# A decoder layer with a selective scan: VectorE makes the next step's dBu ahead of this step's scan

## The chip, the cores and the metric

The kernel runs on one core of a Trainium2 chip. The metric is device time in microseconds (us), as the median of three runs. A separate execution was profiled; its trace is what the rows below come from.

## What is computed

The reference is one decoder layer over x of 4 rows x 512 tokens x 512 features (float32), in three parts with a layer norm behind each: multi-query attention, a selective state-space scan (Mamba) over a second input, and a second attention with a routed mixture of experts. The change touches the scan alone:

```python
def step(state, inp):
    d, b, c, u = inp
    dA = jnp.exp(d[..., None] * A)
    state = state * dA + (d * u)[..., None] * b[:, None, :]
    y = jnp.einsum('bdn,bn->bd', state, c)
    return (state, y)
_, ys = jax.lax.scan(step, state0, (dt_t, B_t, C_t, u_t))
y = jnp.moveaxis(ys, 0, 2)
y = y + D[None, :, None] * x
y = y * silu(z)
```

There are 512 inner features and 16 states. For each pair of (128 features, state) the recurrence over the 512 tokens is one line of length 512 in each of 128 partitions.

## The kernel before

The work of a row of x is a long program for five engines that runs four times, the rows overlapping: while the second attention and the router of row r run, the scan of row r+1 is worked in between. First comes row 0's own start (projections, then its first attention with all of its scan), then three rounds of a loop (second attention of row r, router, first attention of row r+1), then the second attention of row 3, and last the experts, which are not touched.

The scan of a row has STEPS = 64 steps, i = 16c + n, for 4 chunks c of 128 features and 16 states n. Five queues take part in step i, each in its own `slot(i)`:

- SyncE (L340, L352) loads bcr[i % 3], which holds B and C of state n for all tokens, broadcast over 128 partitions (512 KB from memory). The ring has RING = 3 places. The load of step i+3 is issued when hc of step i is done, since hc is the last reader of that place.
- ScalarE (L830) makes dA = exp(dt * A), two steps ahead, in a ring of 4.
- VectorE (L1135) makes dBu = du * B (L1142, two buffers) and then the scan st = st * dA + dBu over the tokens (L1147, three buffers). The scan waits by semaphore for its own engine's dBu (dbu_ok).
- GpSimd, POOL in the profile (L1429), makes hc = st * C (L1437, four buffers), when the scan is done and PE has used the old hc.
- TensorE, PE in the profile (L484), adds hc into a PSUM bank with an identity matmul (L492), three steps behind.

All queues run in the order in which they are written. The places of the slots are laid down by hand. In row 0, `unit_steps` (L93) gives two steps to each of the 32 units of the first attention: VectorE does `slot(2u)`, `slot(2u+1)`, then `top1(u+2)`, which takes the maxima of a later unit's scores (L1167) and their negative multiple (L1168). In the other rows 44 of the 64 steps lie in the second attention: two per head from head 2 on (`head_slot`, L83) and four between groups of four heads (`gap_slot`, L88); the 20 left lie in the first attention, at most one per unit. In a head, VectorE's order (L1313 to L1330) is: maxima of the next head's scores, slot, `scaled` of the head before (L1297, its output to attnT), `sums` (L1303, 1/den), slot. In some slots VectorE does more behind the scan: steps toward the next chunk's dt (`absolute`, `fold`, `inputs`: L1112, L1122, L1127, L1128) and the last sum of the chunk before (`finish`, L1133).

The names of semaphores that matter: bc_in (a row of bcr has landed), dbu_ok, scan_ok and dug_ok (VectorE's own dBu, scan, and du of a chunk), dA_ok, hc_ok, ya_ps (PE has added hc).

```python
sp.dma_start(bcr[:, i % RING]..., wide(bc_dram[r1, i % NS:i % NS + 1, :], 0, P)).then_inc(bc_in[i % RING], 16)
if i is not None and ahead and i + RING < STEPS:
    wait1(hc_ok, i + 1)
    rows_of(i + RING)
```

Of the kernel before, what the change touches and what calls it, by code (L numbers as in the profile page):

```python
# [37 lines left out]
DC, DI, NS, RK, TAPS = 256, 512, 16, 16, 4  # L38
# [16 lines left out]
RING, AHEAD, HRING, LAG = 3, 4, 4, 3  # L55
STEPS = NS * NC
# [62 lines left out]
def build(nc, a, out):  # L119
# [3 lines left out]
    with sems, ctx:  # L123
# [5 lines left out]
        def signal(name, per, primed=False):  # L129
            signals[name] = Signal(row_sems.enter_context(nc.semaphore(name)), per, primed)  # L130
            return signals[name]

        def sem(name):
            return sems.enter_context(nc.semaphore(name))
# [17 lines left out]
        def rb(name, shape, dt=F32):  # L152
            return rows.enter_context(nc.sbuf_tensor(name, shape, dt))
# [36 lines left out]
        uc, du = rb("uc", [P, NC, T]), rb("du", [P, NC, T])  # L190
        xdbl, dtv = rb("xdbl", [XR, T]), rb("dtv", [P, 2, T])
        zb, fb = rb("zb", [P, T]), rb("fb", [P, 2, T])
        bcr = rb("bcr", [P, RING, 2, T])
        dA = rb("dA", [P, AHEAD, T])
        dBu = rb("dBu", [P, 2, T])
# [26 lines left out]
        bc_in = [sem(f"bc_in{i}") for i in range(RING)]  # L222
# [24 lines left out]
        dbu_ok, scan_ok, y_fin = signal("dbu_ok", STEPS), signal("scan_ok", STEPS), signal("y_fin", NC)  # L247
        dug_ok, hc_ok = signal("dug_ok", NC), signal("hc_ok", STEPS)
# [19 lines left out]
        def waits(engine, base):  # L268


            def wait(s, k):
                value = base[s.per] + k if k else base[s.per]
                if not (isinstance(value, int) and value <= 0):
                    engine.wait_ge(s.handle, value)

            def wait1(s, k):
                value = base[s.per] + (s.per + k)
                if not (isinstance(value, int) and value <= 0):
                    engine.wait_ge(s.handle, value)

            return wait, wait1
# [3 lines left out]
        def fixed(r):  # L285
            return {per: r * per for per in PERS}

        def counted(engine, b):
            return {per: engine.snap(b * per) for per in PERS}
# [18 lines left out]
        def uses(ring, i):  # L308

            return i // ring + 1  # L310

        def per_row(ring, i):
            return len(range(i % ring, STEPS, ring))
# [767 lines left out]
        def _(v):  # L1081
            tt, ts, stt = nc.vector.tensor_tensor, nc.vector.tensor_scalar, nc.vector.scalar_tensor_tensor
            copy = nc.vector.tensor_copy

            def stepper(s, wait):
                def step(instruction):
                    s.by(instruction)
                    wait(s, s.n)
                return step

            def mixer(wait, wait1, r):
                step = stepper(vsm, wait1)

                def taps(c):
                    if c < 2:
                        if c == 0:
                            wait(ygT_ps, NT)
                        wait(scan_ok, STEPS)
                        step(nc.vector.memset(xpad[:, c % 2, 0:TAPS - 1], 0.0))
                    wait1(xpad_in, c + 1)  # L1100
                    step(ts(uc[:, c, :], xpad[:, c % 2, 0:T], convw[:, c, 0:1], convb[:, c:c + 1], ALU.mult, ALU.add))
                    for j in range(1, TAPS):
                        ins = stt(uc[:, c, :], xpad[:, c % 2, j:j + T], convw[:, c, j:j + 1], uc[:, c, :], ALU.mult, ALU.add)
                        if j < TAPS - 1:
                            step(ins)
                    xc_ok.by(ins)

                def absolute(c):
                    if c:
                        wait1(dug_ok, c)  # L1110
                    wait1(dtp_out, c + 1)
                    abs_ok.by(stt(zb[:], du[:, c, :], -1.0, du[:, c, :], ALU.mult, ALU.max))  # L1112

                def fold(c, k):

                    q = dtv[:, c % 2, :]
                    wait1(factor_ok, NF * c + k + 1)
                    if k:
                        wait1(fold_ok, NF * c + k)
                    elif c >= 2:  # L1120
                        wait1(dA_ok, NS * (c - 1))
                    fold_ok.by(stt(q, fb[:, k % 2, :], FACTORS[k][1], q if k else zb[:], ALU.add, ALU.mult))  # L1122

                def inputs(c):
                    q = dtv[:, c % 2, :]
                    wait1(fold_ok, NF * (c + 1))
                    step(stt(q, du[:, c, :], 0.0, q, ALU.max, ALU.add))  # L1127
                    dug_ok.by(tt(du[:, c, :], q, uc[:, c, :], ALU.mult))  # L1128

                def finish(c):  # L1130
                    wait1(ya_ps, NS * (c + 1))
                    wait1(dug_ok, c + 1)
                    y_fin.by(stt(uc[:, c, :], uc[:, c, :], dskip[:, c:c + 1], ps[:, 7, :], ALU.mult, ALU.add))  # L1133

                def slot(i):  # L1135
                    if i is None:
                        return
                    c, n = divmod(i, NS)
                    if n == 0:
                        wait1(dug_ok, c + 1)  # L1140
                    v.wait_ge(bc_in[i % RING], r * (16 * per_row(RING, i)) + 16 * uses(RING, i))
                    dbu_ok.by(tt(dBu[:, i % 2, :], du[:, c, :], bcr[:, i % RING, 0, :], ALU.mult))  # L1142
                    wait1(dA_ok, i + 1)
                    wait1(dbu_ok, i + 1)
                    if i >= RING:
                        wait1(hc_ok, i - RING + 1)
                    scan_ok.by(nc.vector.tensor_tensor_scan(st[:, i % RING, :], dA[:, i % AHEAD, :], dBu[:, i % 2, :], 0.0,  # L1147
                                                            ALU.mult, ALU.add))
                    if n == 0 and c + 1 < NC:
                        absolute(c + 1)  # L1150
                    if c + 1 < NC:
                        if 3 <= n < 3 + NF:
                            fold(c + 1, n - 3)
                        if n == 3 + NF:
                            inputs(c + 1)
                    if n == LAG and c:
                        finish(c - 1)

                return taps, absolute, fold, inputs, finish, slot
# [78 lines left out]
            def second_attention(wait, wait1, r, ahead):  # L1238
                step = stepper(vs2, wait)
                taps, absolute, fold, inputs, finish, slot = mixer(wait, wait1, r + 1)  # L1240

                def rotate(src, t, cos, sin):
# [151 lines left out]
            restart()  # L1394
            wait, wait1 = waits(v, fixed(-1))
            taps, absolute, fold, inputs, finish, slot = mixer(wait, wait1, 0)
            for c in range(NC):
                taps(c)
# [6 lines left out]
            with v.Fori(0, B - 1) as b:  # L1405
                restart()
                wait, wait1 = waits(v, counted(v, b))
                second_attention(wait, wait1, b, True)
                taps, absolute, fold, inputs, finish, slot = mixer(wait, wait1, b + 1)
                first_attention(wait, wait1, b + 1, lambda u: unit_steps(u, True), slot, finish)  # L1410
            restart()
            wait, wait1 = waits(v, fixed(B - 1))
# [526 lines left out]
```

## Time and profile before

| | us |
|---|---|
| median of three runs | 2547.83 (2545.32 to 2551.07) |
| the profiled execution's own time | 2543.69 |
| its span in the trace | 2541.9 |
| VectorE busy in the span | 1436.7 (57%) |
| TensorE busy in the span | 2189.8 (86%) |
| POOL busy in the span | 632.6 (25%) |
| 256 scans (L1147), busy | 345.6, mean 1.350 |
| 256 dBu (L1142), busy | 200.4, mean 0.783 |

Matmuls are pipelined and their ends are modelled, so a busy PE is not PE at its peak. An operation's time in the trace begins when it starts and ends when its result is written, and it holds any time in which the engine was stopped inside it. Back-to-back operations overlap by about 0.1 us in their recorded times.

### The profile page before, as it was taken

The page shows a single profiled execution, that of the slowest core. Times are in us where ns is not written, and L with a number is a line of the kernel's source. Part 1 is how long each engine was busy: PE and PEld are TensorE (multiplying, and loading weights), DVE is VectorE, ACT ScalarE, POOL GpSimd, SP SyncE. Part 2 cuts the span into 40 slices and gives each one's busy share as a digit, 9 for nine tenths or more (in the row PEclk, how much of TensorE's full clock was granted, in tenths as well). Part 3 has the DMA queues.
Part 4 walks back from the last instruction along what each step waited for, and adds up shares of the span by engine and source line. Part 5 has one row for each costly group of instructions (what it writes and reads, how often), then busy time and mean ns, then how long its engine had stood idle before and what let it go on. Part 6 is the DMA issues. An engine that isn't in the chain of part 4 may idle for free. (4 is left out here: it accounts for less than half of the span.)

```text
span 2541.9 us, 31383 instructions
## 1 busy us (share of the span) xinstructions
PE 2189.8 (86%) x8143; PEld 1147.8 (45%) x8143; DVE 1436.7 (57%) x2383; ACT 1068.8 (42%) x3031; POOL 632.6 (25%) x620
## 2 busy tenths in 40 slices
PE   4876788999998889999979899999789996799994
PEld 2322244554544445545434455444345554455552
DVE  3799865776477557764775667647743332311113
ACT  1554235544364354543743644436434443122221
POOL 0244321333212213332222223322220000133332
PEclk9698799999989899999999999999989998799997
DMA  4444312333422114343321133342211101743335
GB/s 141 149 149 153 129 51 75 119 114 136 146 92 76 59 69 131 110 141 133 101 84 61 59 125 125 133 135 96 70 50 34 34 1 60 254 102 65 67 67 157
DMA packets 99888, 257.33 MB, mean 101 GB/s; under 512 B 13313, under 2 KB 14849, under 8 KB 99025
## 3 DMA queue, kind: packets, MB, share of 16 engines
q1 hardware_dynamic: 90960, 234.69, 27.6%
q0 software_dynamic: 8736, 20.45, 4.4%
q8 instruction: 76, 1.25, 0.2%
q14 instruction: 116, 0.94, 0.1%
HBM read 230.85 MB, written 24.79 MB: 101 GB/s over the span
## 5 line engine op out<-in xcount | busy, mean ns | idle before, releaser
L1437 POOL TENSOR_TENSOR hc<-st,bcr 128x512 f32<-128x512 f32 x256 | 361.8, 1413 | 1051.3 <-DVE st L1147 964.2
L1147 DVE TENSOR_TENSOR_SCAN st<-dA,dBu 128x512 f32<-128x512 f32 x256 | 345.6, 1350 | 31.1 <-ACT dA L836 1.5
L454 PE MATMUL ps<-wring,xT 128*128 128x512 f32 x768 | 343.9, 597 | 0.9 <-ACT xT L920 0.9
L492 PE MATMUL ps<-hc,ident 128*128 128x512 f32 x512 | 285.8, 654 | 18.7 <-POOL hc L1437 7.8
L454 PE MATMUL ps<-wring,attnT 128*128 128x512 f32 x640 | 280.2, 593 | 11.6 <-DVE attnT L1173 6.3
L454 PEld LDWEIGHTS ps<-wring,xT 128*128 128x128 f32 x768 | 144.2, 191 | 181.1 <-issue 179.3
L674 PE MATMUL ps<-kv,qT 128*128 128x512 f32 (+3 forms) x512 | 181.3, 472 | 42.7 <-ACT prob L969 40.4
L449 PE MATMUL ps<-ident,prob 128*128 128x128 f32 x1280 | 196.5, 282 | 21.9 <-ACT turned L888 8.5
L836 ACT ACTIVATE dA<-dtv,a_neg 128x512 f32<-128x512 f32 x256 | 185.1, 727 | 63.8 <-DVE st L1147 63.8
L1644 PE MATMUL ps<-wgu,xT 128*128 x624 | 201.3, 466 | 4.5 <-issue 2.4
L1142 DVE TENSOR_TENSOR dBu<-du,bcr 128x512 f32<-128x512 f32 x256 | 200.4, 783 | 6.2 <-DVE qrot L1272 0.7
L449 PEld LDWEIGHTS ps<-ident,prob 128*128 128x128 f32 x1280 | 153.1, 145 | 108.5 <-issue 72.4
L454 PEld LDWEIGHTS ps<-wring,attnT 128*128 128x128 f32 x640 | 120.9, 190 | 164.8 <-issue 161.8
L1284 DVE TENSOR_REDUCE mx<-ps 128x1 f32<-128x512 f32 (+3 forms) x256 | 114.8, 485 | 107.5 <-PE ps L675 105.0
L539 PE MATMUL ps<-kv,qT 32*128 32x384 f32 (+3 forms) x512 | 122.2, 549 | 48.3 <-ACT prob L879 46.7
L969 ACT ACTIVATE prob<-ps,nmx,rms 128x512 f32<-128x512 f32 (+3 forms) x256 | 156.4, 627 | 0.0
L697 PE MATMUL ps<-turned,kv 128*128 128x512 f32 (+3 forms) x512 | 153.9, 445 | 1.0
L879 ACT ACTIVATE prob<-ps,nmx1b 128x512 f32<-128x512 f32 (+3 forms) x256 | 133.6, 535 | 48.4 <-DVE nmx1b L1168 46.1
L1644 PEld LDWEIGHTS ps<-wgu,xT 128*128 128x128 f32 x624 | 117.3, 193 | 74.6 <-issue 25.8
L958 ACT ACTIVATE sqj<-ps 128x128 f32<-128x128 f32 x256 | 67.4, 278 | 189.7 <-PE ps L454 189.7
L1423 POOL TENSOR_SCALAR rms<-ssq 128x4 f32<-128x4 f32 (+1 forms) x96 | 29.4, 306 | 439.8 <-ACT sqj L958 274.6
L1167 DVE TENSOR_REDUCE mx<-ps 128x2 f32<-128x1024 f32 (+3 forms) x128 | 103.5, 809 | 47.2 <-PE ps L541 47.1
(201 smaller groups left out, 3013.5 us busy)
## 6 DMA issues: line engine op xcount, KB each, us to landing
bcr<-bc_scratch SPq DMA_DIRECT2D x256, 512.0 KB, 3.7
wring<-in_qw SPq DMA_DIRECT2D x16, 1024.0 KB, 5.0
wring<-in_ow SPq DMA_DIRECT2D x16, 1024.0 KB, 6.8
wgu<-in_wgu SPq DMA_DIRECT2D x8, 1408.0 KB, 6.7
wring<-in_kvw SPq DMA_DIRECT2D x8, 1024.0 KB, 8.7
xT<-in_xT SPq DMA_DIRECT2D x4, 1024.0 KB, 7.1
wring<-in_wo SPq DMA_DIRECT2D x4, 1024.0 KB, 7.1
wring<-wq_scratch SPq DMA_DIRECT2D x4, 1024.0 KB, 8.7
```

The lines of the kernel that those rows point to most:

```text
L449: return nc.tensor.transpose(dst, src, ident[:])
L454: last = mm(dst, lhs(k), rhs(k), start=(k == 0), stop=(k == n - 1))
L492: ya_ps.by(mm(ps[:, 7, :], ident[:], hc[:, i % HRING, :], start=(n == 0), stop=(n == NS - 1)))
L674: mm(ps[:, i, 0:n], qT[:, h % G2, i * P:(i + 1) * P], k2T[:, c, 0:n], start=True, stop=False)
L697: last = mm(ps[:, 6, j * P:T], v2[:, j, c * D2:(c + 1) * D2], probT2[:, h % 2, at:at + T - j * P], start=(j == 0), stop=(j == NT - 1))
L836: dA_ok.by(go(dA[:, i % AHEAD, :], dtv[:, c % 2, :], ACT.Exp, scale=a_neg[:, c, n:n + 1]))
L879: last = go(prob1[:, u % 2, e, 0:n], ps[:, 2 * (u % 2) + e, 0:n], ACT.Exp, bias=nmx1b[:, u % 2, e:e + 1], scale=float(D1) ** -0.5, accum_o ...
L969: p2_exp.by(go(prob[:, h % 2, STARTS[i]:STARTS[i] + n], ps[:, i, 0:n], ACT.Exp, bias=nmx[:, h % 2, i:i + 1], scale=rms[:, i, h % G2:h % G2 ...
L1142: dbu_ok.by(tt(dBu[:, i % 2, :], du[:, c, :], bcr[:, i % RING, 0, :], ALU.mult))
L1147: scan_ok.by(nc.vector.tensor_tensor_scan(st[:, i % RING, :], dA[:, i % AHEAD, :], dBu[:, i % 2, :], 0.0, ALU.mult, ALU.add))
L1437: hc_ok.by(tt(hc[:, i % HRING, :], st[:, i % RING, :], bcr[:, i % RING, 1, :], ALU.mult))
L1644: last = mm(ps[:, 2 + 2 * half + j % 2, 0:I], xT[:, j % 2, k, :], wgu[:, bass.ds(e, 1), k, half * I:(half + 1) * I].rearrange("p o i -> p ...
```

## The change

Within `slot(i)` VectorE no longer makes dBu of step i and scans it. It makes dBu of step i+1 and then scans step i, whose dBu was made one slot earlier. Slot 0 makes dBu of steps 0 and 1. The waits go with the instruction: dBu of step i+1, now in slot i, waits for the landing of bcr of step i+1 and, new, for the scan of step i-1, which read the buffer that it overwrites. No other queue is changed.

```diff
+                def entry(i):
+
+                    c, n = divmod(i, NS)
+                    if n == 0:
+                        wait1(dug_ok, c + 1)
+                    if i >= 2:
+                        wait1(scan_ok, i - 1)
+                    v.wait_ge(bc_in[i % RING], r * (16 * per_row(RING, i)) + 16 * uses(RING, i))
+                    dbu_ok.by(tt(dBu[:, i % 2, :], du[:, c, :], bcr[:, i % RING, 0, :], ALU.mult))
+
                 def slot(i):
                     if i is None:
                         return
                     c, n = divmod(i, NS)
-                    if n == 0:
-                        wait1(dug_ok, c + 1)
-                    v.wait_ge(bc_in[i % RING], r * (16 * per_row(RING, i)) + 16 * uses(RING, i))
-                    dbu_ok.by(tt(dBu[:, i % 2, :], du[:, c, :], bcr[:, i % RING, 0, :], ALU.mult))
+                    if i == 0:
+                        entry(0)
+                    if i + 1 < STEPS:
+                        entry(i + 1)
                     wait1(dA_ok, i + 1)
                     wait1(dbu_ok, i + 1)
```

The lines of the changed file are ten further down from here on: the scan is L1157 there, dBu L1143.

VectorE's order in row 0, in a unit of the first attention: two slots, the maxima of a later unit (L1167 and L1168, or L1177 and L1178), and the next unit's first slot. The scan prints as SCALAR_TENSOR_TENSOR here; bc_in0 to bc_in2 are the three places of the ring. Before:

```order
L1142 TENSOR_TENSOR dBu<-du,bcr 128x512 [waits bc_in0]
L1147 SCALAR_TENSOR_TENSOR st<-dA,dBu 128x512 [waits hc_ok,dbu_ok,dA_ok]
L1142 TENSOR_TENSOR dBu<-du,bcr 128x512 [waits bc_in1]
L1147 SCALAR_TENSOR_TENSOR st<-dA,dBu 128x512 [waits hc_ok,dbu_ok,dA_ok]
L1167 TENSOR_REDUCE mx<-ps 128x2 [waits s1_ps]
L1168 TENSOR_SCALAR nmx1b<-mx 128x2 [waits v_step1]
L1142 TENSOR_TENSOR dBu<-du,bcr 128x512 [waits bc_in2]
```

And now, the same place:

```order
L1143 TENSOR_TENSOR dBu<-du,bcr 128x512 [waits bc_in1,scan_ok]
L1157 SCALAR_TENSOR_TENSOR st<-dA,dBu 128x512 [waits hc_ok,dbu_ok,dA_ok]
L1143 TENSOR_TENSOR dBu<-du,bcr 128x512 [waits bc_in2,scan_ok]
L1157 SCALAR_TENSOR_TENSOR st<-dA,dBu 128x512 [waits hc_ok,dbu_ok,dA_ok]
L1177 TENSOR_REDUCE mx<-ps 128x2 [waits s1_ps]
L1178 TENSOR_SCALAR nmx1b<-mx 128x2 [waits v_step1]
L1143 TENSOR_TENSOR dBu<-du,bcr 128x512 [waits bc_in0,scan_ok]
```

At each dBu the ring place waited for is that of one step later, and scan_ok is a wait that was not there.

VectorE's order in the loop, second attention: the first slot of the last head of a group, `scaled` and `sums`. The rows ISA are waits and the sums of their values. Before:

```order
L1142 TENSOR_TENSOR dBu<-du,bcr 128x512 [waits bc_in2]
L279 ISA
L279 ISA [waits dA_ok]
L279 ISA [waits dbu_ok]
L1147 SCALAR_TENSOR_TENSOR st<-dA,dBu 128x512 [waits hc_ok]
L274 ISA
L274 ISA [waits o2_ps]
L1297 TENSOR_TENSOR attnT<-turned,ps 128x512 [waits rd2_out]
L274 ISA
L274 ISA [waits p2_exp]
L1303 RECIPROCAL rden<-den 128x4 [waits rd2_ps]
```

And now:

```order
L1142 ISA [waits scan_ok]
L1143 TENSOR_TENSOR dBu<-du,bcr 128x512 [waits bc_in0]
L279 ISA
L279 ISA [waits dA_ok]
L279 ISA [waits dbu_ok]
L1157 SCALAR_TENSOR_TENSOR st<-dA,dBu 128x512 [waits hc_ok]
L274 ISA
L274 ISA [waits o2_ps]
L1307 TENSOR_TENSOR attnT<-turned,ps 128x512 [waits rd2_out]
L274 ISA
L274 ISA [waits p2_exp]
L1313 RECIPROCAL rden<-den 128x4 [waits rd2_ps]
```

The scan, `scaled` and `sums` now stand behind a wait for the ring's next place (bc_in0 where bc_in2 stood).

## Rows read from the trace of the kernel before

**Rows 1.** The page: busy time of each engine, share of the span, instructions.

```profile
PE 2189.8 (86%) x8143; PEld 1147.8 (45%) x8143; DVE 1436.7 (57%) x2383; ACT 1068.8 (42%) x3031; POOL 632.6 (25%) x620
```

**Rows 2.** Busy time by stretch, row 0: stretch, length; PE, PEld, DVE, ACT, POOL.

```profile
160.00:303.00 143.00, 99.95 (x341) 39.90 (x339) 138.32 (x148) 64.69 (x162) 62.51 (x43) 0.82 0.46 153
```

**Rows 3.** Groups by line, DVE, 160 to 303: busy us, mean ns | idle before.

```profile
L1147 DVE TENSOR_TENSOR_SCAN st<-dA,dBu 128x512 f32<-128x512 f32 x44 | 70.0, 1591 | 3.9
```

**Rows 4.** Timeline, row 0: start us, us, engine, line; first scan, one step, last scan.

```profile
88.74 1.23 DVE L1147 TENSOR_TENSOR_SCAN st<-dA,dBu 128x512 f32<-128x512 f32 x1 [0.19 <-ACT dA L836]
...
238.46 1.57 POOL L1437 TENSOR_TENSOR hc<-st,bcr 128x512 f32<-128x512 f32 x1 [2.06 <-DVE st L1147]
239.00 2.12 DVE L1147 TENSOR_TENSOR_SCAN st<-dA,dBu 128x512 f32<-128x512 f32 x1
...
241.25 1.27 POOL L1437 TENSOR_TENSOR hc<-st,bcr 128x512 f32<-128x512 f32 x1 [1.22 <-DVE st L1147]
...
242.46 0.68 DVE L1142 TENSOR_TENSOR dBu<-du,bcr 128x512 f32<-128x512 f32 x1
...
243.23 1.23 DVE L1147 TENSOR_TENSOR_SCAN st<-dA,dBu 128x512 f32<-128x512 f32 x1
244.37 0.67 DVE L1142 TENSOR_TENSOR dBu<-du,bcr 128x512 f32<-128x512 f32 x1
...
245.12 2.12 DVE L1147 TENSOR_TENSOR_SCAN st<-dA,dBu 128x512 f32<-128x512 f32 x1
...
300.89 2.12 DVE L1147 TENSOR_TENSOR_SCAN st<-dA,dBu 128x512 f32<-128x512 f32 x1
```

**Rows 5.** One line's view, L341, two bcr loads: SyncE's issue, then its landing.

```profile
L341 SPq DMA_DIRECT2D bcr<-bc_scratch x1: 328/328/328, 240.1 to 240.1; - x1
...
DMA to landing us min/median/max: 3.7/3.7/3.7
...
L341 SPq DMA_DIRECT2D bcr<-bc_scratch x1: 328/328/328, 242.6 to 242.6; - x1
...
DMA to landing us min/median/max: 4.3/4.3/4.3
```

**Rows 6.** Timeline, DVE, row 0: a fold, and a dBu that does not read it.

```profile
160.94 0.67 DVE L1122 SCALAR_TENSOR_TENSOR dtv<-fb,dtv 128x512 f32<-128x512 f32 x1
161.52 1.75 DVE L1142 TENSOR_TENSOR dBu<-du,bcr 128x512 f32<-128x512 f32 x1
```

**Rows 7.** Timeline, second attention, last head of group 1: POOL, DVE, PE.

```profile
498.39 1.27 POOL L1437 TENSOR_TENSOR hc<-st,bcr 128x512 f32<-128x512 f32 x1 [2.62 <-DVE st L1147]
...
502.17 0.67 DVE L1142 TENSOR_TENSOR dBu<-du,bcr 128x512 f32<-128x512 f32 x1
...
502.96 2.08 DVE L1147 TENSOR_TENSOR_SCAN st<-dA,dBu 128x512 f32<-128x512 f32 x1
...
505.48 0.69 DVE L1297 TENSOR_TENSOR attnT<-turned,ps 128x512 f32<-128x512 f32 x1 [0.43 <-PE ps L697]
...
506.08 0.17 DVE L1303 RECIPROCAL rden<-den 128x4 f32<-128x4 f32 x1
...
506.70 0.60 PE L449 MATMUL ps<-ident,rden 128*128 128x128 f32 x4
```

**Rows 8.** One line's view, L341: the load that lands behind 502.17.

```profile
L341 SPq DMA_DIRECT2D bcr<-bc_scratch x1: 333/333/333, 499.9 to 499.9; - x1
...
DMA to landing us min/median/max: 3.6/3.6/3.6
```

**Rows 9.** Timeline, PE, the same place in groups 2 and 3: idle before, releaser.

```profile
577.42 0.65 PE L449 MATMUL ps<-ident,rden 128*128 128x128 f32 x4 [0.42 <-DVE rden L1303]
...
654.59 0.69 PE L454 MATMUL ps<-wring,attnT 128*128 128x512 f32 x1 [1.47 <-DVE attnT L1297]
```

**Rows 10.** First attention of row 1, 707 to 830: groups by line, DVE.

```profile
L1142 DVE TENSOR_TENSOR dBu<-du,bcr 128x512 f32<-128x512 f32 x20 | 13.7, 687 | 0.1
```

**Rows 11.** The same stretch, waits of ACT: us in total, times, longest.

```profile
ACT prob L879 <- DVE nmx1b L1168: 9.4, 8, 5.5
```

## The prediction

> **What bounds the kernel now.** I read the page first. TensorE is busy 86% of the span and VectorE 57% [rows 1]; but these are averages over stages with different limits, so the question is which engine sets the pace where scan slots are worked. The busy time by stretch answers it for row 0's first attention, where all 64 steps of a row are packed into 32 units: from 160 to 303 us VectorE is busy 138.3 of 143.0 us, TensorE 100.0, ScalarE 64.7 and POOL 62.5 [rows 2]. The groups by line add that VectorE's idle time before its 44 scans there is 3.9 us in all [rows 3]: this is the short wait between a dBu and its own scan. So in row 0 whatever VectorE loses or gains is time of the kernel. In the other rows TensorE leads, and VectorE counts only where TensorE waits for it.
>
> The timeline shows one two-slot unit of row 0 [rows 4]: scans start at 239.00, 243.23 and 245.12, so two slots take 6.12 us. The 64 scans start from 88.74 to 300.89 [rows 4]. Of the 31 two-slot steps between the first and the 63rd, I count 14 of 6.1 to 6.2 us, 8 of 6.6 to 7.0 (mean 6.8), 8 of 7.2 to 9.1 (where folds or a wait for TensorE lie between) and a last one of 4.7, where no maxima are left.
>
> Then the loads. POOL's hc ends at 241.25 + 1.27 = 242.52 [rows 4]; SyncE issues the load into the place that it freed at 242.6, and it lands 4.3 us later, at 246.9 [rows 5]. The dBu that needs it starts at 248.58 in the kernel before, so nobody waits. The load before it is issued at 240.1 and lands after 3.7 us, at 243.8 [rows 5], for the dBu at 244.37 [rows 4]. A ring of three is just deep enough.
>
> **The change part by part.**
>
> *The wait between dBu and scan goes.* From dBu to its scan VectorE takes 0.77 us start to start (242.46 to 243.23) [rows 4], while an operation that does not read the one before follows it after 0.58 us (160.94 to 161.52) [rows 6]. So 0.18 us per slot can be saved, 0.2 in the loop, where the same pair takes 0.79 (502.17 to 502.96) [rows 7]. In the second of two adjoining slots it is given back: dBu now overwrites what the scan just before it reads, so it must wait for that scan's end, where before it started 0.09 us ahead of the end (244.37 against 243.23 + 1.23 = 244.46) [rows 4]. The Trainium skill, VectorE: DVE Perf Modes, section "The DRAIN you can't avoid", says that a semaphore between chained VectorE operations costs nothing extra. By that rule nothing would be saved here, and the forecast would stand 4 us higher, near 2571; the two spacings disagree with it, and I go by them.
>
> *The wait for a row of bcr moves one slot forward.* This is the large term. Slot i now waits for row i+1, whose load can be issued only when hc of step i-2 is done. The scan of step i stands behind that wait, and hc of step i behind the scan, so every second slot closes a loop: scan ends, 0.13 us later hc starts (241.12 to 241.25), hc 1.27 [rows 4], 0.1 to the issue, 3.7 to the landing [rows 5], 0.58 from dBu to scan [rows 6], scan 1.23 [rows 4]. Sum: 7.0 us for two slots. Before, the loop went over three slots and had slack. The trace shows directly what would be late: the rows that land at 243.8 and 246.9 would now be wanted by the slots at 242.46 and 244.37 [rows 4, 5], 1.3 and 2.5 us too late.
>
> *Row 0.* No two-slot step can be shorter than 7.0. The 14 of 6.12 lose 0.88 each, 12.3 us; the 8 of mean 6.8 lose 0.2 each, 1.7; the last one loses 2.3; the 8 long ones keep their other limits and save 0.18 each, 1.4. Together +15 us, all on the path, since VectorE has no other slack. What sets the landing is the unknown: 3.6 is the shortest beside it [rows 8], 4.3 the value where two loads overlap [rows 5]. With 3.6 the step is 6.9 and the sum +13; with 4.3 it is 7.6 and the sum +31. I take 3.7, since loads that wait for each other's slots are spread evenly and rarely overlap. The Trainium skill, DMA: Bandwidth & Descriptors, section "Anatomy of one DMA — SWDGE (gpsimd) path", fits a DMA as 2.0 us plus its bytes over 436 GB/s; an estimate from that page for 512 KB is 3.2 us, which would make the step 6.5 and the forecast about 2559. The loads of this trace took longer, and they count.
>
> *POOL and VectorE stop each other.* hc that starts at 238.46 ends at 240.03, and the scan started at 239.00 takes 2.12 us in place of 1.23 [rows 4]. In the new order VectorE waits for a load while hc runs, so much of this 0.9 us will go, but into the wait for the load: the loop of 7.0 has no collision in it. Cost nothing, gain nothing.
>
> *Second attention of rows 1 to 3.* Slots are 2 to 5 us apart within a group of heads, and by the same subtraction 12 of the 44 slots of a row would find the next row not landed. In rows 7 and 8 the load issued at 499.9 lands at 503.5 and the slot at 502.17 would want it: 1.3 us late, about their mean. Most of it is hidden, because `scaled` behind the slot waits for TensorE anyway. In the first group I find nothing left. In the second, hc at 498.39 [rows 7] is itself 1.1 later, through its own slot's wait; the load lands near 504.6, the scan ends near 506.4 in place of 505.04, `scaled` starts there in place of 505.48 and `sums` is done 0.9 later; TensorE, which takes 1/den at 506.70 [rows 7], stands 0.5 us. In the next two groups TensorE already waits for VectorE at this place, by 0.42 and 1.47 us [rows 9], so delays pass through whole: 0.9 and 0.75 by the same steps. That makes 2.2 us per row and +6.5 for three. Bounds: 0, if all is hidden, and 12 x 1.3 = 16 per row, +47, if nothing is.
>
> *First attention of rows 1 to 3.* 20 slots in 123 us [rows 10] are 6.2 apart, two slots 12 us: no load is late. Here the 0.2 us counts where ScalarE waits for the negative maxima behind a slot: 8 times in a row, one of them the opening wait of 5.5 [rows 11]. Seven times 0.2 is 1.4 per row; not all stand behind a slot, so I take 1, -3 in all (0 to -4).
>
> *Nothing else moves.* The order of SyncE's queue, POOL's and TensorE's is the same; the experts are untouched. Slot 0 holds one dBu more and slot 63 none.
>
> **Sum.** +15 + 6.5 - 3 = +18.5 us. On the profiled execution's own 2543.7 that is 2562.2; that execution lies 4.1 us under the median of the runs, so on the median I forecast **2566 us**, 0.7% slower. A measurement of this kernel can tell about 0.2%, 5 us, from no change.
>
> **Rivals.**
>
> - *The landing is nearer 4.3 us.* Before, every second load of row 0 took that [rows 5]. Against it: those were pairs issued 2.5 us apart, and an even spacing of 3.5 us parts them. It gives +31 + 3.5, about 2582. Chance 0.10.
> - *The late rows stop TensorE in rows 1 to 3.* If half of the 16 us per row comes through, +24 joins the +15, less 3: about 2584; all of it, 2607. For it: TensorE waits for VectorE in rows 9. Against it: the waits of `scaled` for TensorE that swallow it. Chance 0.07.
> - *Faster: the rows arrive in time, and only the short wait goes.* A load would have to land within 1.8 us of its issue (242.6 to 244.37) [rows 4, 5]; from that point the loop no longer binds. 32 first slots of row 0 save 0.18 each, 5.8, and the first attentions 3: about 2539. Against it: no load in these rows lands in under 3.6 us. Chance 0.06.
> - *No change to speak of.* Row 0's end might wait for something that is late anyway. Against it: VectorE's 138 of 143 us [rows 2]. Within 5 us of 2548. Chance 0.09.
>
> **How the numbers follow.** My case has 0.68, its own range 2558 to 2576. The range 2553 to 2585 holds it, the heavier landing and part of the second rival; it leaves out the faster case, the upper part of the second rival and half of the unchanged one, under 2 in 10. Chances: faster 0.06, within 0.2% 0.09, slower 0.85.
>
> **What would show it.** In the changed profile: in row 0, idle time of VectorE before dBu, released by bcr's load, 1 to 2 us in most slots, where the line had none; two-slot steps near 7.0; hc 1.27 and scans 1.23 with few collisions; SyncE's issue 0.1 behind hc. In the second attention a few waits before dBu of up to 2 us and TensorE's waits for VectorE's 1/den up by 2 us a row. I am wrong if scans of row 0 keep their 6.1 us per two slots, or if TensorE's idle time in the loop grows by more than row 0 does.

## The result and the profile after

The changed kernel takes 2571.07 us (median of four runs, 2566.4 to 2572.27) against 2547.19 us for the kernel before on the same chip. The ratio is 1.0079, with a 95% interval of 1.006 to 1.0099: 0.8% slower, some 15 to 25 us. The forecast was 2566.

The page of the changed kernel has these rows; in the groups by line the columns are busy time, mean ns of one, idle time before them and what ended most of it:

```profile
PE 2206.8 (86%) x8143; PEld 1157.7 (45%) x8143; DVE 1388.3 (54%) x2383; ACT 1067.8 (42%) x3031; POOL 621.6 (24%) x620
...
L1157 DVE TENSOR_TENSOR_SCAN st<-dA,dBu 128x512 f32<-128x512 f32 x256 | 314.5, 1229 | 1.4 <-issue 1.4
...
L1143 DVE TENSOR_TENSOR dBu<-du,bcr 128x512 f32<-128x512 f32 x256 | 194.1, 760 | 101.4 <-DMA bcr<-bc_scratch 88.9
```

VectorE is busy 48 us less than before [rows 1], and the program is longer. Each scan is now 1.229 us in the mean, where it was 1.350: the stops of the scans by POOL are gone in row 0, where none is longer than 1.22 us, and nearly gone in rows 1 to 3, where three still take over 1.5. And VectorE stands 88.9 us in front of dBu until a load of bcr has landed. Busy time by stretch for row 0's first attention shows that VectorE has lost its place as the engine without a pause there, 125.7 of 162.0 us against 138.3 of 143.0 [rows 2]. TensorE's mean granted clock (third number from the end) is lower too, 0.75 for 0.82, but TensorE does not hold up the loop: in all but four steps of row 0, POOL's hc starts 0.13 or 0.14 us behind its scan. The stretch now:

```profile
160.00:322.00 162.00, 114.98 (x369) 45.38 (x367) 125.66 (x154) 69.03 (x172) 58.73 (x45) 0.75 0.41 140
```

The timeline shows one two-slot unit of row 0, to be read against [rows 4] (start, us, engine, line; in brackets the idle time before, and who ended it):

```profile
284.52 1.22 DVE L1157 TENSOR_TENSOR_SCAN st<-dA,dBu 128x512 f32<-128x512 f32 x1
...
285.87 1.26 POOL L1447 TENSOR_TENSOR hc<-st,bcr 128x512 f32<-128x512 f32 x1 [2.72 <-DVE st L1157]
287.37 0.69 DVE L1143 TENSOR_TENSOR dBu<-du,bcr 128x512 f32<-128x512 f32 x1 [1.63 <-DMA bcr<-bc_scratch]
287.98 1.22 DVE L1157 TENSOR_TENSOR_SCAN st<-dA,dBu 128x512 f32<-128x512 f32 x1
...
291.13 0.69 DVE L1143 TENSOR_TENSOR dBu<-du,bcr 128x512 f32<-128x512 f32 x1 [0.50 <-DMA bcr<-bc_scratch]
291.74 1.22 DVE L1157 TENSOR_TENSOR_SCAN st<-dA,dBu 128x512 f32<-128x512 f32 x1
```

and the view of the load line gives the load between them:

```profile
L341 SPq DMA_DIRECT2D bcr<-bc_scratch x1: 328/328/328, 287.2 to 287.2; - x1
...
DMA to landing us min/median/max: 3.8/3.8/3.8
```

This is the loop that the prediction wrote down: the scan ends at 285.74, hc runs from 285.87 to 287.13, its place is loaded from 287.2 to 291.0, dBu starts at 291.13, and the scan two slots behind the first at 291.74. Both of the unit's dBu wait for a load. In row 0 this is the only thing for which VectorE stands idle longer than 0.15 us. The waits before dBu (us in total, times, longest), in the whole program and then in row 0 alone:

```profile
DVE dBu L1143 <- DMA bcr<-bc_scratch: 88.9, 90, 2.6
```

```profile
DVE dBu L1143 <- DMA bcr<-bc_scratch: 48.2, 54, 2.0
```

The two profiled spans differ by 28.6 us (2570.5 against 2541.9), a little more than the runs do. Where this went is read from first and last scans. Each row's part is taken from the start of its first scan to the end of its last; the ends of row 0 are 88.74 and 300.89 + 2.12 before [rows 4], and 91.56 and 322.45 now:

| us | before | after | |
|---|---|---|---|
| start to row 0's first scan (not touched) | 88.7 | 91.6 | +2.8 |
| row 0's scans | 214.3 | 230.9 | **+16.6** |
| rows 1 to 3, scans of the three together | 1139.5 | 1144.0 | +4.5 |
| between the rows' scans (not touched) | 370.4 | 370.4 | 0 |
| behind row 3's last scan (not touched) | 729.0 | 733.6 | +4.6 |

In the eleven further kernels profiled below, the first row varies from 88.3 to 94.0, the fourth from 368 to 377 and the last from 728.6 to 733.6 us, in no relation to the order of dBu and scan. Row 0 holds more closely: where its order and its loads are as before, it is 214.2 to 215.0 us (e2, e9, e10 below). In rows 1 to 3 the same code can differ by 6 us: they take 1144.0 here and 1137.9 in e2, which has the same order there. So single spans of these rows say little below some 6 us, and the experiments are read by stretch and by the interval of the runs.

### The profile page after: what moved, and what is told of

Same layout as the page of the kernel before. It is cut to its first block and busy times, and to the rows that moved or that the text cites. A ratio compares the mean times of both kernels' runs of the same rounds, so it can differ in the third digit from the quotient of the medians.

```text
span 2570.5 us, 31628 instructions
## 1 busy us (share of the span) xinstructions
PE 2206.8 (86%) x8143; PEld 1157.7 (45%) x8143; DVE 1388.3 (54%) x2383; ACT 1067.8 (42%) x3031; POOL 621.6 (24%) x620
## 5 line engine op out<-in xcount | busy, mean ns | idle before, releaser
L1447 POOL TENSOR_TENSOR hc<-st,bcr 128x512 f32<-128x512 f32 x256 | 353.7, 1382 | 1087.3 <-DVE st L1157 949.7
L1157 DVE TENSOR_TENSOR_SCAN st<-dA,dBu 128x512 f32<-128x512 f32 x256 | 314.5, 1229 | 1.4 <-issue 1.4
L492 PE MATMUL ps<-hc,ident 128*128 128x512 f32 x512 | 288.3, 660 | 22.9 <-ACT prob L879 8.8
L1143 DVE TENSOR_TENSOR dBu<-du,bcr 128x512 f32<-128x512 f32 x256 | 194.1, 760 | 101.4 <-DMA bcr<-bc_scratch 88.9
L879 ACT ACTIVATE prob<-ps,nmx1b 128x512 f32<-128x512 f32 (+3 forms) x256 | 133.5, 535 | 46.3 <-DVE nmx1b L1178 46.3
L1177 DVE TENSOR_REDUCE mx<-ps 128x2 f32<-128x1024 f32 (+3 forms) x128 | 103.4, 808 | 52.0 <-PE ps L541 52.0
```

The source lines that it names most:

```text
L492: ya_ps.by(mm(ps[:, 7, :], ident[:], hc[:, i % HRING, :], start=(n == 0), stop=(n == NS - 1)))
L879: last = go(prob1[:, u % 2, e, 0:n], ps[:, 2 * (u % 2) + e, 0:n], ACT.Exp, bias=nmx1b[:, u % 2, e:e + 1], scale=float(D1) ** -0.5, accum_o ...
L1447: hc_ok.by(tt(hc[:, i % HRING, :], st[:, i % RING, :], bcr[:, i % RING, 1, :], ALU.mult))
```

## The experiments

Each was timed in 5 to 12 runs against 17 of the kernel before on the same chip; e9 to e11 ran on another chip than the rest. The column of us turns the interval into time; the last two are stretches of the trace as in the table above. Before stands at 214.3 and 1139.5, the changed kernel at 230.9 and 1144.0.

| | ratio (95% interval) | us against before | row 0 | rows 1 to 3 |
|---|---|---|---|---|
| e1, new order in row 0 alone | 1.0076 (1.0063 to 1.0089) | +16 to +23 | 230.9 | 1139.0 |
| e2, new order in rows 1 to 3 alone | 1.0009 (1.0001 to 1.0018) | 0 to +5 | 214.2 | 1137.9 |
| e3, old order, the load's wait alone | 1.0154 (1.0139 to 1.0169) | +35 to +43 | 238.5 | 1151.9 |
| e4, new order, B and C loaded apart | 0.9951 (0.9938 to 0.9964) | -16 to -9 | 210.1 | 1133.2 |
| e5, old order, B and C loaded apart | 0.9995 (0.9983 to 1.0007) | -4 to +2 | 215.2 | 1139.2 |
| e6, as e4, both behind hc, C first | 1.0129 (1.0107 to 1.0152) | +27 to +39 | 238.9 | 1147.1 |
| e7, e4 and a third dBu buffer in row 0 | 0.9939 (0.9915 to 0.9963) | -22 to -9 | 208.3 | 1133.1 |
| e8, e4 and 23 hc on VectorE in row 0 | 0.9917 (0.9897 to 0.9937) | -26 to -16 | 201.0 | 1132.3 |
| e9, new order in second attention alone | 1.0046 (1.0033 to 1.006) | +8 to +15 | 214.5 | 1142.2 |
| e10, new order behind it alone | 0.9994 (0.9982 to 1.0007) | -5 to +2 | 215.0 | 1134.0 |
| e11, e7 and e8 together | 0.9949 (0.9933 to 0.9966) | -17 to -9 | 199.9 | 1131.0 |

### e1 and e2: in which rows the time is lost

```diff
-                    if i == 0:
+                    if not (isinstance(r, int)):
+                        entry(i, False)
+                    elif i == 0:
                         entry(0)
-                    if i + 1 < STEPS:
+                    if (isinstance(r, int)) and i + 1 < STEPS:
                         entry(i + 1)
```

(r is a number in row 0 alone; e2 has `not isinstance(r, int)`; False leaves out the wait for the scan.)

> The new order in row 0 alone; rows 1 to 3 keep dBu and scan of the same step. Theory (the wait for the next row of bcr closes a loop over two slots in row 0, and that is most of the loss): row 0 as in the changed kernel, two-slot steps of 7.0 to 7.1 us, VectorE waiting some 80 us for bcr's loads in row 0, and a total about 17 us above the kernel before (0.6 to 0.75%). Rival A (the loss is in rows 1 to 3, where late rows stop TensorE): at most 5 us above before. Rival B (the new wait for VectorE's own scan costs, not the load): also near 17, so this run does not part it from the theory.

> The new order in rows 1 to 3 alone; row 0 as in the kernel before, steps of 6.1 us. Theory: 0 to 8 us above before, about 4 (late rows in the second attention less the short wait saved in the first). Rival A: 15 us or more. The two partial kernels should add up to the whole change, 24 us.

Row 0 of e1 takes the same 230.9 us as in the changed kernel, and e1's interval covers nearly all of the loss. e2 leaves row 0 at 214.2 and costs 0 to 5. By their ratios the two make 21.7 us together, the whole change 20.1. Rival A, that the loss is in rows 1 to 3, where late rows stop TensorE, falls. VectorE's wait for loads is 50.7 us in e1 (expected: some 80) and 37.0 in e2. Of the changed kernel's 88.9 only 48.2 lie in row 0; the other 40.7, 36 waits in three rows, cost little.

### e3: the wait without the order

```diff
-                    v.wait_ge(bc_in[i % RING], r * (16 * per_row(RING, i)) + 16 * uses(RING, i))
+                    j = min(i + 1, STEPS - 1)
+                    if i == 0:
+                        v.wait_ge(bc_in[0], r * (16 * per_row(RING, 0)) + 16)
+                    v.wait_ge(bc_in[j % RING], r * (16 * per_row(RING, j)) + 16 * uses(RING, j))
                     dbu_ok.by(tt(dBu[:, i % 2, :], du[:, c, :], bcr[:, i % RING, 0, :], ALU.mult))
```

> The order of before, dBu and scan of the same step, but dBu of step i also waits for the landing of the row of step i+1, as if it were made one slot earlier; no wait for the scan is added. Theory: the loop of row 0 is 0.13 + 1.27 + 0.1 + 3.7 + 0.77 + 1.23 = 7.2 us per two slots, so the loss is that of the change and a little more, 24 to 30 us above before. Rival B: no loss, within 3 us of before. Rival A: a loss, but with row 0 at 6.1 us per two slots.

Row 0 does what the loop says: 16 of its 31 two-slot steps take 7.1 to 7.3 us, where 7.2 was worked out, and it grows by 24.2. The wait alone, with no wait for the scan, is enough to make the loss; rival B falls. The total missed: +35 to +43 where 24 to 30 was expected, since rows 1 to 3 lose 12.4 us too, and the changed kernel only 4.5 there. TensorE's waits in e3 (us in total, times, longest) tell where most of this lies:

```profile
PE ps L449 <- DVE rden L1306: 8.1, 6, 1.7
PE ps L454 <- DVE attnT L1300: 7.7, 3, 3.0
```

Before, these two were 1.3 and 4.4 us (below). It seems, then, that in the changed kernel what the new order saves within a slot covers a good part of what the late rows cost in rows 1 to 3; as these rows differ by 6 us with the same code, this is not shown.

### e4 and e5: B's half of the place is loaded sooner

```diff
-                        wait1(hc_ok, i + 1)
-                        rows_of(i + RING)
+                        wait1(dbu_ok, i + 1)
+                        rows_of(i + RING, 0)
+                        wait1(hc_ok, i + 1)
+                        rows_of(i + RING, 1)
```

This is SyncE's slot; rows_of(i, k) loads half k of the place (256 KB, a semaphore of its own); VectorE waits for B's, POOL for C's. No memory is added. In SyncE's queue the load of B stands behind the load of C of the step before, which waits for that step's hc.

> The changed order, with B and C of a row in two loads of half the size and a semaphore each; B's half of a place is loaded again once dBu has read it (behind hc of the step before, as SyncE's queue has it), a whole slot earlier than now, C's half behind hc as now. Theory: B lands about 3 us after its issue and one slot ahead of its reader, the loop is over three slots again, VectorE's wait for loads falls from 89 to under 10 us, row 0 steps are 6.1 us or below, and the total lies 3 to 9 us below before. Rival B: the loss of 24 us stays, since order and wait for the scan stay. Rival A with stops of TensorE by the order itself: about half the loss stays.

> Control for e4: the split loads with the order of before. Theory (in the order of before every row lands ahead of its reader, so loads cost nothing there): within 4 us of before, and the 11 us by which e4 beats before belong to the new order: 3 in row 0, the rest in rows 1 to 3. Rival (half loads and the early reload of B are the gain, the order gives none): 8 to 12 us below before, level with e4.

The control e5 is level with before, so half loads bring nothing by themselves. With them the new order is 9 to 16 us faster than before, a little more than expected, where with whole loads it is 15 to 25 slower. VectorE's wait for loads in e4 is 4.2 us in all. This settles the cause: e4 keeps both the order and VectorE's wait for its own scan, and gains; the loss of the changed kernel is the wait for the load.

The timeline of a unit of e4 shows what then sets row 0's pace:

```profile
255.19 1.22 DVE L1161 TENSOR_TENSOR_SCAN st<-dA,dBu 128x512 f32<-128x512 f32 x1
...
256.44 0.69 DVE L1147 TENSOR_TENSOR dBu<-du,bcr 128x512 f32<-128x512 f32 x1
...
256.54 1.71 POOL L1451 TENSOR_TENSOR hc<-st,bcr 128x512 f32<-128x512 f32 x1 [2.51 <-DVE st L1161]
257.05 2.28 DVE L1161 TENSOR_TENSOR_SCAN st<-dA,dBu 128x512 f32<-128x512 f32 x1
...
261.28 1.21 DVE L1161 TENSOR_TENSOR_SCAN st<-dA,dBu 128x512 f32<-128x512 f32 x1
```

From dBu to its scan VectorE takes 0.61 us, not 0.77 [rows 4]. But the unit takes 6.09 us (255.19 to 261.28) in place of 6.12, since hc, which starts 0.1 behind dBu and is itself 1.71 long, stops the scan for 1.07 us (2.28 for 1.21), where it was 0.89 before (2.12 for 1.23) [rows 4]: the stop eats the gain.

### e6: a longer landing, as a dose

```diff
                         wait1(hc_ok, i + 1)
-                        rows_of(i + RING)
+                        rows_of(i + RING, 1)
+                        rows_of(i + RING, 0)
```

> A dose of landing time: the changed order, B and C in loads of their own as in e4, but both issued behind hc, C ahead of B, so that B's issue comes about 0.45 us later than the whole load's did and B lands 3.6 to 3.9 us after it. Theory: the loop of row 0 is 0.13 + 1.27 + 0.1 + 0.45 + 3.7 + 0.58 + 1.23 = 7.46 us per two slots where the changed kernel has 7.1, so row 0 grows by about 0.35 x 27 = 9 us over the changed kernel, to some 239 us from first to last scan, and the total to 30 to 38 us above before. Rival B (the wait for the scan, not the load): as the changed kernel, 24 above. Rival C (half loads land sooner than whole ones and that is what helped e4): below the changed kernel.

Row 0 takes 238.9 us, 8.0 more than in the changed kernel (expected 9), and the total lies at +27 to +39. The loop goes by the landing that VectorE waits for; rivals B and C fall. In the view of the load line, the load of C is issued at 291.0 and lands 3.1 us later; that of B, 0.4 behind it, after

```profile
L341 SPq DMA_DIRECT2D bcr<-bc_scratch x1: 632/632/632, 291.4 to 291.4; - x1
...
DMA to landing us min/median/max: 3.7/3.7/3.7
```

The scan ahead of that hc started at 288.3 (hc at 289.65, less 0.13 and 1.22), and the scan behind this load at 295.85: 7.55 for two slots.

### e7, e8 and e11: what is left in row 0

e7 gives dBu a third buffer in row 0, a tile (rope2) that lies idle there:

```diff
+                def buf(i):
+                    if not isinstance(r, int):
+                        return dBu[:, i % 2, :]
+                    return rope2[:] if i % 3 == 2 else dBu[:, i % 3, :]
...
-                    if i >= 2:
-                        wait1(scan_ok, i - 1)
+                    back = 3 if isinstance(r, int) else 2
+                    if i >= back:
+                        wait1(scan_ok, i - back + 1)
```

> e4 with a third buffer for dBu in row 0 (a tile that lies idle there), so that dBu waits for the scan of two steps before, not for the one just before it. If the wait for VectorE's own scan gives back 0.18 us in the second slot of each unit, as the prediction has it: 32 x 0.18 = 5.8 us below e4. If POOL's stop of the scan takes up what is saved there: 0 to 2 us below e4, with scans of 2.3 to 2.5 us in the second slots.

Row 0 is 1.8 us shorter than in e4, not 5.8. That lies in the 0 to 2 us of the second reading, but its reason fails too: the scans are as long as in e4, 2.28, not longer. In some units the gain is there, 0.13 us, 5.95 for 6.08; in others the time is 6.04 to 6.2. In those it is the load of B again: a dBu starts 0.09 us behind its landing. Toward the end of the row, one load is issued at 274.5 and lands 3.6 us later, at 278.1, and dBu starts at once:

```profile
276.98 1.21 DVE L1167 TENSOR_TENSOR_SCAN st<-dA,rope 128x512 f32<-128x512 f32 x1
278.23 0.69 DVE L1153 TENSOR_TENSOR dBu<-du,bcr 128x512 f32<-128x512 f32 x1
```

e8 takes 23 products hc from POOL, those first in a unit with nothing else behind their scan, and has VectorE make them behind the next dBu; POOL leaves these steps out:

```diff
+                    if i and by_vector(r, i - 1):
+                        k = i - 1
...
+                        wait1(scan_ok, k + 1)
+                        wait1(hc_ok, k)
...
+                        hc_ok.by(tt(hc[:, k % HRING, :], st[:, k % RING, :], bcr[:, k % RING, 1, :], ALU.mult))
                     wait1(dA_ok, i + 1)
```

> e4 with hc of 23 steps of row 0 (those first in a unit with nothing else of VectorE behind their scan) made by VectorE itself behind the next dBu, where POOL's hc stopped the next scan. Theory (a scan beside hc takes 2.28 in place of 1.21 us since the two engines stop each other): each of these units loses the 1.07 us stop and pays about 0.6 for the product, so two-slot steps fall from 6.08 to about 5.6 and the total lies 8 to 11 us below e4, if the loads, which land only 0.13 us ahead there, keep up. Rival (the scan is long for another reason): 23 x 0.6 = 14 us above e4.

The timeline of a unit of e8:

```profile
259.01 1.21 DVE L1175 TENSOR_TENSOR_SCAN st<-dA,dBu 128x512 f32<-128x512 f32 x1
260.25 0.69 DVE L1153 TENSOR_TENSOR dBu<-du,bcr 128x512 f32<-128x512 f32 x1
...
260.86 0.68 DVE L1170 TENSOR_TENSOR hc<-st,bcr 128x512 f32<-128x512 f32 x1
261.46 1.22 DVE L1175 TENSOR_TENSOR_SCAN st<-dA,dBu 128x512 f32<-128x512 f32 x1
...
264.62 1.21 DVE L1175 TENSOR_TENSOR_SCAN st<-dA,dBu 128x512 f32<-128x512 f32 x1
```

VectorE does an operation more and the unit is shorter, 5.61 us: the scan behind hc takes 1.22. Row 0 is 9.1 us shorter than in e4, and the kernel 16 to 26 us faster than before, the lowest ratio of the study, though its interval overlaps those of e7 and e11. That a scan is long because POOL works beside it is shown by this. The Trainium skill, SBUF — State Buffer, section "Who interferes with whom", has the rule: a VectorE instruction with two inputs in SBUF contends with a GpSimd instruction that reads SBUF, and the one that comes second is blocked, not slowed. The rows of e4 agree: hc waits out dBu (1.71 for 1.27), and the scan waits out hc.

> e8 with the third dBu buffer of e7 in row 0. Theory: in e7 the third buffer gained 0.13 us per unit only until the loads of B became the limit; in e8 hc is done sooner by 0.4 us, so its load is issued sooner and the loads have room. Then the gain stays: some 25 units by 0.13 us, two-slot steps of 5.5 us in place of 5.61, row 0 about 3 us shorter than in e8 (197 from first to last scan). Rival (the gain is not to be had, whatever the loads do): row 0 within 1 us of e8.

Row 0 of e11 is 1.1 us shorter than e8's, not 3: units of 5.47 to 5.52 come first in a chunk, 5.63 to 5.67 later, where dBu again starts within 0.1 us of B's landing. The expectation that the loads would now have room was wrong. Its runs spread by 18 us (2524.6, the profiled one, to 2542.6), so whether it beats e8 is not known.

### e9 and e10: the two stretches of rows 1 to 3

```diff
+                def made_ahead(i):
+                    return not isinstance(r, int) and 0 < i < SHARED
...
+                    if not made_ahead(i):
+                        entry(i, False)
+                    if i + 1 < STEPS and made_ahead(i + 1):
+                        entry(i + 1)
```

(e10: `i > SHARED`; SHARED is 44.)

> The new order only in the 44 slots of the second attention of rows 1 to 3, the old one elsewhere. If the late rows there cost what the prediction said, 2.2 us per row: TensorE waits for 1/den about 6 us longer than before in all (7.3 against 1.3 us, as in the changed kernel), 3 to 7 us above before. If they cost nothing: within 2 us.

> The new order only in the 19 slots behind them, in the first attention of rows 1 to 3, where no row lands late. Prediction: the saved 0.16 us per slot is worth 1 us per row: 2 to 4 us below before, the 20 slots from first to last scan about 1.3 us shorter in each row, TensorE's wait for prob down from 46.7 to some 44 us. If it is worth nothing: within 1 us, no shorter.

By the trace e9 is near what was expected: rows 1 to 3 are 2.7 us longer than before, and TensorE's wait for 1/den is 5.4 us, 4.1 more. In e10 they are 5.5 us shorter, more than expected: the 20 slots take 92.4 to 92.5 us from first to last scan, where they took 94.6, 93.8 and 96.9 before. TensorE's waits in e10 (prob are ScalarE's exponentials of the first attention's scores):

```profile
PE ps L539 <- ACT prob L879: 42.8, 45, 6.6
...
PE ps L449 <- DVE rden L1316: 1.3, 3, 0.4
```

The runs say otherwise. e9 lost 8 to 15, where 3 to 7 was expected; its profiled execution was the fastest of the six (2552.6 us, the others 2554.9 to 2563.4), so the trace does not show what the others lost. e10 is level with before, -5 to +2, which holds both the expected gain of 2 to 4 and none. And e9 and e10 together fit badly with e2, which is the two at once and lost 0 to 5. This is not settled: a few us in three rows are at the edge of what these runs tell.

## Why the prediction was right, and where not

**VectorE sets the pace of row 0: right.** What VectorE lost there came through (e1), and what it gained too (e8).

**The large term, the loop over two slots: right in mechanism, a little too small.** Predicted were 7.0 us per two slots and +15 for row 0. The 14 steps that were 6.12 now take 7.03 to 7.46, mean 7.15, and the two-slot steps together gain 19.2 us. Class by class: the 14 short ones +14.4 (predicted 12.3), the 8 middle ones +3.5 (1.7), the last +2.4 (2.3), the 8 long ones -1.1 (-1.4). The landing was sized well: 3.68 us in the mean over the 61 loads that the row issues (3.3 to 4.0), for 3.7. What the sum left out is the 0.1 us from the landing to the start of its reader (issue at 287.22, 3.81 to the landing at 291.03, dBu at 291.13), in every loop; and it had 0.58 us from dBu to scan, where the trace has 0.61. The row's end gives 2.6 us back, which the sum had not counted: slot 63 has no dBu, and its scan and the one before take 1.20 and 1.22 us, not stopped by POOL as before (2.12). So the row as a whole grew by 16.6. That the forecast of the row came so near is in part luck: the steps were 4.3 us more than forecast, and the row's end took 2.6 of it off. The Trainium skill, DMA: Bandwidth & Descriptors, section "Anatomy of one DMA — SWDGE (gpsimd) path", gives its fit for DMAs issued on GpSimd's path. The estimate of 3.2 us that the prediction drew from it does not hold for these loads, which SyncE issues: they took 3.68. (By the prediction's own steps 3.2 us would have given some 2557, not 2559.)

**The wait between dBu and scan: right in size, 0.16 us for 0.18, and paid back as said.** In e4, where no load disturbs, the second slot's dBu starts 0.03 behind the scan's end (256.44 against 256.41), where it was 0.09 ahead [rows 4]: 0.12 lost for 0.16 won. A third buffer, in e7, brings this back only while B's load is in time. The Trainium skill, VectorE: DVE Perf Modes, section "The DRAIN you can't avoid", says, of a chain of eight copies, that the semaphore costs nothing extra. For dBu and the scan that reads it the two spacings, 0.77 and 0.61 us, speak against it. That the time by this rule, near 2571, is what the runs gave is chance: it denies a saving that is there, and makes up for the row-0 term that was too small.

**POOL and VectorE stop each other: right.** No scan of row 0 in the changed kernel is longer than 1.22 us, and the time so freed went into the wait for the load. e4 shows the other side: with the loads in time the stop is back, longer than before, and in the units without other work it leaves 0.04 us of the 0.18 that the rival "faster" counted on. Row 0 gains 4.2 us in e4, where that rival had 5.8.

**Second attention of rows 1 to 3: near in sum, wrong in its parts.** The late rows came as counted: VectorE waits for a load 12 times in each row, 40.7 us in all, where 12 times 1.3 us a row would be 47. Predicted were stops of TensorE of 0.5, 0.9 and 0.75 us per row in groups 1, 2 and 3 beyond those of before, 2.2 in all. The timeline of row 1, PE, against [rows 7, 9]:

```profile
527.06 0.65 PE L449 MATMUL ps<-ident,rden 128*128 128x128 f32 x4 [0.73 <-DVE rden L1313]
...
598.28 0.65 PE L449 MATMUL ps<-ident,rden 128*128 128x128 f32 x4 [1.32 <-DVE rden L1313]
...
675.58 3.70 PE L454 MATMUL ps<-wring,attnT 128*128 128x512 f32 x8 [1.61 <-DVE attnT L1307]
```

Over the three rows group 1 lost 0.73, 1.28 and 1.51 us, more than forecast. Two loads ahead of it took 5.2 and 4.8 us to land in row 1 (issued at 507.7 and 512.4), not 3.6; in rows 2 and 3 the same two took 6.2 and 5.4, and 6.5 and 5.5, and the loss grows with them. Why they landed so late is open. Group 2 went from 0.42 to 1.32, 1.26 and 1.19, as forecast. Group 3 did not move (1.61, 1.45 and 1.33 against 1.47): there the row was only 0.37 us late, and a wait for TensorE just ahead had taken up what came before. The sum is 2.0 us per row, for a forecast of 2.2; that the parts make up for each other is luck. TensorE's waits, before and then after:

```profile
PE ps L539 <- ACT prob L879: 46.7, 46, 6.6
...
PE ps L449 <- DVE rden L1303: 1.3, 3, 0.4
```

```profile
PE ps L539 <- ACT prob L879: 44.2, 44, 6.6
PE ps L449 <- DVE rden L1313: 7.3, 6, 1.5
```

**First attention of rows 1 to 3: right in size, its path not shown.** TensorE's wait for prob fell by 2.5 us (predicted -3), and in e10 by 3.9; in the first attentions of rows 1 to 3 alone, it fell from 8.7 to 7.8 us a row in both kernels. But ScalarE's wait for the negative maxima, through which this was to come, did not fall: in row 1's stretch it went from 9.4 [rows 11] to 11.2 us, and in the whole program from 46.1 to 46.3. By which wait the gain arrives stays open.

**The sum.** +18.5 was predicted. The terms as measured make 16.6 in row 0, 6.0 at 1/den and -2.5 at prob: +20.1. The ratio of the runs gives the same; to the tenth this is chance, as its interval is 10 us wide. The forecast of 2566 was 5 us low; 1.6 of it is the row-0 term, and the rest lies within the interval of the runs.

## What to carry to other kernels

Before an instruction is moved ahead of the one that frees its next input, write down the loop from that freeing through the load to the reader, and count over how many iterations it closes: the ring of three was deep enough for a loop over three slots and too short for the same loop over two. A place that holds two operands with different last readers can be freed in halves; here this let the same reordering gain 9 to 16 us where it had lost 15 to 25, with no more memory. And where VectorE and GpSimd both work on SBUF in a stretch that VectorE bounds, giving work to GpSimd can cost more than doing it: 0.6 us on VectorE in place of a stop of 1.07.

## What the runs showed of the hardware

A load of half the size landed hardly sooner: the median from issue to landing is 3.7 us for 512 KB and 3.4 for 256 KB:

```profile
bcr<-bc_scratch SPq DMA_DIRECT2D x256, 512.0 KB, 3.7
```

```profile
bcr<-bc_scratch SPq DMA_DIRECT2D x512, 256.0 KB, 3.4
```

(the changed kernel, then e4). So splitting was worth it for the earlier issue, not for a shorter transfer. From a load's landing to the start of the dBu that waits for it, and from the end of POOL's hc to SyncE's issue, the changed kernel shows 0.09 us each, in nearly every slot of row 0.

And POOL's hc holds up even a VectorE operation on two elements per partition. In the changed kernel the negative multiple of the maxima takes 0.17 us in the 63 units where no hc runs beside it. In the other 65 it takes 0.25 to 1.11 us, and in each of them it ends within 0.04 us behind the end of hc, whether it started early or late in it:

```profile
240.99 0.17 DVE L1178 TENSOR_SCALAR nmx1b<-mx 128x2 f32<-128x2 f32 x1
...
281.88 1.27 POOL L1447 TENSOR_TENSOR hc<-st,bcr 128x512 f32<-128x512 f32 x1 [1.81 <-issue]
282.75 0.42 DVE L1178 TENSOR_SCALAR nmx1b<-mx 128x2 f32<-128x2 f32 x1
...
289.32 1.27 POOL L1447 TENSOR_TENSOR hc<-st,bcr 128x512 f32<-128x512 f32 x1 [2.19 <-PE ps L492]
289.54 1.08 DVE L1178 TENSOR_SCALAR nmx1b<-mx 128x2 f32<-128x2 f32 x1
```
